# One load moved to another queue, two subtractions moved to GpSimd, and a first load split over two queues

## The diff under test

The load of `lora_a` moves from the ScalarE queue, where it was second, to the SyncE queue, behind the four loads of `lora_b`. The first load of x (group 0, left columns) becomes two transfers of 64 images each, one on each of the two queues. The effective weight of the first two parts in the order (3 and 0) is written to SBUF, into the space of `w_nat`, and GpSimd makes their low parts from there; the other two stay in PSUM and VectorE makes their low parts. TensorE's waits ahead of the context bias and of the first large product follow the new owners.

```diff
--- before.py
+++ after.py
@@ -49,6 +49,8 @@
     SPLIT_COL = WIN * CHUNKS[1][1] - PAD
     AHEAD = 5
     ORDER = (3, 0, 1, 2)
+    BY_POOL = ORDER[:2]
+    BY_DVE = ORDER[2:]
     LANDED = 16
     assert N == P and OUT_CH == C and NL * RANK == P and M == L == BANK == 512 and CG * WIN == SQ
     assert PER_BANK == KT * WIN
@@ -151,7 +153,8 @@
         lora_ps = sem("lora_ps")
         weff_ready = sem("weff_ready")
         wt_hi_ready = sem("wt_hi_ready")
-        wt_lo_ready = sem("wt_lo_ready")
+        wt_lo_pool = sem("wt_lo_pool")
+        wt_lo_dve = sem("wt_lo_dve")
         xt_ready = sem("xt_ready")
         conv_ps = sem("conv_ps")
         conv_ready = sem("conv_ready")
@@ -180,6 +183,16 @@
             picked = row.rearrange("p (j w t s) -> p t j s w", w=WIN, t=KT, s=WIN)[:, lt]
             return copy(slots, picked)
 
+        def load_first(queue, images):
+            queue.dma_start(xp[images, 0:CG, PAD:PAD + SPLIT_COL], x[images, 0:CG, 0:SPLIT_COL]
+                            ).then_inc(x_left_in[0], LANDED)
+
+        def weff(lt):
+            return w_nat[:, lt, :] if lt in BY_POOL else ps_y[:, lt, :]
+
+        def low_part(subtract, lt):
+            return subtract(wt_lo[:, lt, :], weff(lt), wt_hi[:, lt, :].bitcast(F32), ALU.subtract)
+
         def repeat_toep(copy, a):
             return copy(toep[a * SQ:(a + 1) * SQ], toep[0:SQ])
 
@@ -191,13 +204,14 @@
             for q in range(QUADS):
                 sp.dma_start(b_nat[q * SQ:(q + 1) * SQ].rearrange("j i k r -> j i (k r)"),
                              lora_b[2 * q:2 * q + 2].rearrange("i (j k) r -> j i (k r)", j=SQ)).then_inc(b_in, LANDED)
+            sp.dma_start(a_nat[:], lora_a.rearrange("i r l -> (i r) l")).then_inc(a_in, LANDED)
 
             def load_half(g, side):
                 cols = (slice(0, SPLIT_COL), slice(SPLIT_COL, L))[side]
                 sp.dma_start(xp[:, g * CG:(g + 1) * CG, PAD + cols.start:PAD + cols.stop], x[:, g * CG:(g + 1) * CG, cols]
                              ).then_inc((x_left_in, x_right_in)[side][g], LANDED)
 
-            load_half(0, 0)
+            load_first(sp, slice(0, P // 2))
             load_half(0, 1)
             for t in range(MT):
                 sp.dma_start(w_nat[:, t, :], ffn_w[t * P:(t + 1) * P, :]).then_inc(w_in[t], LANDED)
@@ -277,6 +291,9 @@
                 pool.wait_ge(xt_ready, len(CHUNKS) * (g + 1))
                 if g == 0:
                     add_bias(g, 0)
+                    for i, lt in enumerate(BY_POOL):
+                        pool.wait_ge(wt_hi_ready, i + 1)
+                        low_part(nc.gpsimd.tensor_tensor, lt).then_inc(wt_lo_pool, 1)
                     c_lo(g, 0)
                     c_lo(g, 1)
                     add_bias(g, 1)
@@ -293,11 +310,11 @@
         @block.scalar
         def _(act):
             act.dma_start(cond_nat[:], cond).then_inc(cond_in, LANDED)
-            act.dma_start(a_nat[:], lora_a.rearrange("i r l -> (i r) l")).then_inc(a_in, LANDED)
             act.dma_start(ctxw_nat[:], ctx_w).then_inc(ctxw_in, LANDED)
             act.wait_ge(lw_zero, 1)
             act.dma_start(lw_rows[0:P:SQ, :], lora_weights.rearrange("(q i) -> q i", q=QUADS)).then_inc(lw_in, LANDED)
             act.dma_start(chan_nat[:], chan_bias.rearrange("(g o) -> g o", o=CG)).then_inc(chan_in, LANDED)
+            load_first(act, slice(P // 2, P))
 
             def load_x(g):
                 act.dma_start(xp[:, g * CG:(g + 1) * CG, PAD:PAD + L], x[:, g * CG:(g + 1) * CG, :]
@@ -349,7 +366,7 @@
                                ps_conv[:, a, :].rearrange("p (w n) -> p w n", n=SQ)).then_inc(conv_ready_act, 1)
             for i, lt in enumerate(ORDER):
                 act.wait_ge(weff_ready, i + 1)
-                nc.scalar.copy(wt_hi[:, lt, :], ps_y[:, lt, :]).then_inc(wt_hi_ready, 1)
+                nc.scalar.copy(wt_hi[:, lt, :], weff(lt)).then_inc(wt_hi_ready, 1)
             for g in range(GROUPS):
                 for o in range(CG):
                     c_hi(g, o)
@@ -407,7 +424,10 @@
             def turn(g, i):
                 lo, hi = CHUNKS[i]
                 if g < 2:
-                    dve.wait_ge((x_left_in if i < 2 else x_right_in)[g], LANDED)
+                    if i < 2:
+                        dve.wait_ge(x_left_in[g], LANDED * (2 if g == 0 else 1))
+                    else:
+                        dve.wait_ge(x_right_in[g], LANDED)
                 elif i == 0:
                     dve.wait_ge(x_in[g - 2], LANDED)
                 if g == 0:
@@ -450,12 +470,11 @@
             dve.wait_ge(lora_taken, KT)
             for i, lt in enumerate(ORDER):
                 dve.wait_ge(wnat_ps, i + 1)
-                nc.vector.tensor_tensor(ps_y[:, lt, :], ps_y[:, lt, :], lora_t[:, lt, :], ALU.add
+                nc.vector.tensor_tensor(weff(lt), ps_y[:, lt, :], lora_t[:, lt, :], ALU.add
                                         ).then_inc(weff_ready, 1)
-            for i, lt in enumerate(ORDER):
-                dve.wait_ge(wt_hi_ready, i + 1)
-                nc.vector.tensor_tensor(wt_lo[:, lt, :], ps_y[:, lt, :], wt_hi[:, lt, :].bitcast(F32), ALU.subtract
-                                        ).then_inc(wt_lo_ready, 1)
+            for i, lt in enumerate(BY_DVE):
+                dve.wait_ge(wt_hi_ready, len(BY_POOL) + i + 1)
+                low_part(nc.vector.tensor_tensor, lt).then_inc(wt_lo_dve, 1)
             dve.wait_ge(bias_ps, 2)
             add_chan(1, GROUPS)
             turn(1, 2)
@@ -522,7 +541,12 @@
                         pe.wait_ge(lo_ready, n + 1)
                     for i, lt in enumerate(ORDER):
                         if n == 0 and c is ct_hi:
-                            pe.wait_ge(wt_hi_ready if w is wt_hi else wt_lo_ready, i + 1)
+                            if w is wt_hi:
+                                pe.wait_ge(wt_hi_ready, i + 1)
+                            elif lt in BY_POOL:
+                                pe.wait_ge(wt_lo_pool, BY_POOL.index(lt) + 1)
+                            else:
+                                pe.wait_ge(wt_lo_dve, BY_DVE.index(lt) + 1)
                         mm = nc.tensor.matmul(ps_y[:, bank, cols], c[:, n % CG, lt * P:(lt + 1) * P], w[:, lt, cols],
                                               start=(i == 0 and c is ct_hi and w is wt_hi),
                                               stop=(i == KT - 1 and c is ct_lo))
@@ -575,11 +599,10 @@
                     mm = nc.tensor.transpose(ps_y[:, lt, t * P:(t + 1) * P], w_perm[:, t, lt * P:(lt + 1) * P], ident[:])
                 mm.then_inc(wnat_ps, 1)
             convolve(1, 0)
-            pe.wait_ge(wt_lo_ready, 1)
+            pe.wait_ge(weff_ready, len(BY_POOL))
             for g in range(1, GROUPS):
                 mm = context_bias(g)
             mm.then_inc(bias_ps, 1)
-            pe.wait_ge(wt_lo_ready, 2)
             for g in range(GROUPS - 1):
                 for o in range(CG):
                     if g == 0 and o == QUADS - 1:
```

## What the kernel has to compute

```python
# x: (128, 32, 512); cond: (128, 128); 4 groups of 8 channels, 9 taps
conv = conv_general_dilated(x, weight, strides=(1,), padding=[(4, 4)], feature_group_count=4)
c = conv + (cond @ c_weight.T)[:, :, None] + bias[None, :, None]
h = einsum('bsd,nrd->nbsr', c, lora_A)                      # 8 adapters of rank 16
lora = einsum('nbsr,nor->bso', h, lora_B * (2.0 * lora_weights)[:, None, None])
out = x + c @ W.T + ffn_bias + lora
```

## The kernel as it stood

| | before |
|---|---|
| median of 3 runs | 138.56 us (138.52 to 138.71) |
| profiled execution | 137.58 us, its span 135.8 us |
| TensorE matmul (PE) busy | 127.8 us, 94% of the span |
| VectorE (DVE) busy | 68.1 us, 50% |
| ScalarE (ACT) busy | 34.3 us, 25% |
| GpSimd (POOL) busy | 82.8 us, 61% |
| DMA | 27.28 MB, mean 201 GB/s |

### Profiler output for the unedited kernel

How to read it: one execution, slowest core, us unless ns; L and a number is a source line. 1 busy time by engine, 2 the same in 40 slices (tenths; PEclk the granted TensorE clock), 3 DMA queues, 4 the chain that set the end, 5 groups by cost and what they waited for, 6 DMA issues and landing times.

```text
span 135.8 us, 2919 instructions
## 1 busy us (share of the span) xinstructions
PE 127.8 (94%) x1207; PEld 91.8 (68%) x1207; DVE 68.1 (50%) x104; ACT 34.3 (25%) x64; POOL 82.8 (61%) x65
## 2 busy tenths in 40 slices
PE   2599999899999999899999999999999999999992
PEld 2443555488568887684765888865856888888891
DVE  3668499989253232494732722993626232224231
ACT  0656939445200009400000067000000156000000
POOL 2200742099999999999995059969950099900000
DMA  3999998583799999995066589240168559223052
GB/s 91 245 367 376 361 342 217 134 209 96 181 368 284 284 296 217 392 408 211 0 153 157 182 203 303 92 154 0 43 148 258 141 139 330 84 104 154 0 206 103
DMA packets 17325, 27.28 MB, mean 201 GB/s; under 512 B 1664, under 2 KB 6432, under 8 KB 17312
## 3 DMA queue, kind: packets, MB, share of 16 engines
q1 hardware_dynamic: 14880, 22.56, 55.6%
q10 hardware_dynamic: 2432, 4.54, 10.1%
HBM read 10.31 MB, written 8.39 MB: 138 GB/s over the span
## 4 chain that ended last, share of the span: by engine, by line
PE 64%; POOL 21%; DMA 5%; DVE 3%; SPq 2%; ACTq 1%; issue 1%; ACT 0%; DVEq 0%
PE ps_y L526 48%; POOL xp L267 12%; PE ps_conv L513 10%; POOL ct_lo L272 8%; PE ps_conv L561 4%; DMA ct<-conv 3%; DMA lw_rows<-_L_ffn_lora_weights_dram 3%; PE ps_y L513 2%; SPq L216 2%; DVE conv L431 2%; DVE bt L391 1%; ACT ct_hi L310 0%; DVE lw_wide L383 0%; ACTq L297 0%; ACTq L296 0%
## 5 line engine op out<-in xcount | busy, mean ns | idle before, releaser
L272 POOL TENSOR_TENSOR ct_lo<-ct,ct_hi 128x512 fp32r<-128x512 f32 x32 | 40.6, 1321 | 20.7 <-ACT ct_hi L310 20.6
L442 DVE TENSOR_TENSOR xp<-ps_y,xp 128x512 f32<-128x512 f32 x31 | 21.3, 686 | 43.8 <-PE ps_y L526 43.8
L267 POOL TENSOR_TENSOR xp<-xp,ffn_bias_rows 128x1024 f32<-128x1024 f32 x16 | 38.1, 2437 | 4.1 <-DMA ffn_bias_rows<-in_L_ffn_bias_dram 2.8
L310 ACT CAST ct_hi<-ct 128x512 fp32r<-128x512 f32 x32 | 19.2, 620 | 70.4 <-DMA ct<-conv 69.6
L526 PE MATMUL ps_y<-wt_hi,ct_hi 128*128 128x512 f32 (+1 forms) x132 | 35.2, 389 | 0.5 <-DVE wt_lo L457 0.5
L526 PE MATMUL ps_y<-wt_hi,ct_lo 128*128 128x512 f32 (+1 forms) x132 | 34.6, 384 | 0.5 <-POOL ct_lo L272 0.5
L526 PE MATMUL ps_y<-wt_lo,ct_hi 128*128 128x512 f32 (+1 forms) x132 | 34.5, 383 | 0.0
L526 PEld LDWEIGHTS ps_y<-wt_hi,ct_hi 128*128 128x128 f32 x132 | 24.0, 188 | 9.4 <-issue 4.2
L526 PEld LDWEIGHTS ps_y<-wt_hi,ct_lo 128*128 128x128 f32 x132 | 24.3, 188 | 5.8 <-POOL ct_lo L272 0.9
L526 PEld LDWEIGHTS ps_y<-wt_lo,ct_hi 128*128 128x128 f32 x132 | 24.4, 188 | 5.0
L513 PE MATMUL ps_conv<-xt,toep 32*32 32x512 f32 x672 | 24.4, 598 | 0.0
(11 more groups left out here) (48 smaller groups left out, 38.4 us busy)
## 6 DMA issues: line engine op xcount, KB each, us to landing
ct<-conv SPq DMA_DIRECT2D x64, 128.0 KB, 3.2
out_dram<-xp SPq DMA_DIRECT2D x15, 512.0 KB, 3.4
xp<-in_x_dram ACTq DMA_DIRECT2D x2, 2048.0 KB, 13.1
xp<-in_x_dram SPq DMA_DIRECT2D x2, 1040.0 KB, 8.3
xp<-in_x_dram SPq DMA_DIRECT2D x2, 1008.0 KB, 10.1
w_nat<-in_L_ffn_W_dram SPq DMA_DIRECT2D x4, 256.0 KB, 7.5
b_nat<-in_L_ffn_lora_B_dram SPq DMA_DIRECT2D x4, 64.0 KB, 3.1
a_nat<-in_L_ffn_lora_A_dram ACTq DMA_DIRECT2D x1, 256.0 KB, 3.7
```

Source lines behind the costliest of these rows:

```text
L267: nc.gpsimd.tensor_tensor(part, part, ffn_bias_rows[:].unsqueeze(1).to_broadcast([P, 2, M]), ALU.add).then_inc(xres_ready, 1)
L272: nc.gpsimd.tensor_tensor(ct_lo[:, o, :], ct[:, o, :], ct_hi[:, o, :].bitcast(F32), ALU.subtract).then_inc(lo_ready, 1)
L310: nc.scalar.copy(ct_hi[:, o, :], ct[:, o, :]).then_inc(hi_ready, 1)
L442: nc.vector.tensor_tensor(row, ps_y[:, n % QUADS, :], row, ALU.add).then_inc(y_ready, 1)
```

## Expected

TensorE was taken to bound the kernel, so only an earlier first large product pays. The terms, -0.1 (weights) + 0 + 0 = -0.1 us, gave about 138.45 us, range 137.9 to 139.1.

## Measured

Run time went up by 2.0%.

| | before | changed |
|---|---|---|
| median, measured together | 138.54 us | 140.82 us (140.11 to 141.23) |
| ratio | | 1.020, 95% interval 1.0151 to 1.0248 |
| profiled execution | 137.58 us, span 135.8 | 141.23 us, span 139.4 |
| TensorE matmul busy | 127.8 us | 129.8 us |
| VectorE busy | 68.1 us | 66.6 us |

The interval leaves no doubt that the kernel is slower; whether by more or less than 2% it doesn't say. The profiled execution of the kernel before was about 1 us faster than its median, so differences between the two profiles come out larger than 2.28 us.

A forecast was written before the change was run, and what follows sets the result against it.

The forecast's parts named there:

- may delay x by up to 0.7 us, which the slack of 1.4 us takes: First load of x: A's bytes may delay it up to 0.7 us; transposes end at 12.00, the convolution starts at 13.38.
- TensorE fills the time from the first large product on: TensorE is almost without a gap from its first product at 26.99 us; only an earlier start of it pays.
- A behind B: Load of A, now behind B: estimated to land at 6.3 to 7.0 us, its first permuted quarter needed at 7.74.
- its strongest way to a slower kernel: A lands after 7.3 us amid x's transfers, LoRA products start 0.6 us late, all behind them moves: 139.15 us.
- the earlier weights: LoRA weights' load issues about 0.45 us sooner, but VectorE copies toep until 5.59 us, so about 0.1 us gained.
- the low parts by GpSimd: Two subtractions in GpSimd's idle time, ending near 25.6 us; VectorE gains 1.2 us, but the first product waits: worth 0.

## Looking back

### Why the prediction was wrong

The prediction was 138.45 us, with a range of 137.9 to 139.1; the kernel took 140.82 us.

**The main cause.** Each of the two transfers of x's first load fills 64 neighbouring partitions, one half of SBUF (the on-chip memory), and with the load cut so the DMA engines move little over half as many bytes in a microsecond. From 7 to 11 us the changed kernel moved 203 GB/s, the kernel before 365, with the DMA engines equally busy. The kernel before with this split alone took 139.92 us, ratio 1.0202, and the changed kernel with the load undivided 137.87 us, ratio 1.0023. With both halves on one queue it was as slow (140.13 us); with the two queues kept and the load cut by channels, or with the even images on one and the odd on the other, it was level with the kernel before (137.88 us both, 365 GB/s both). So the cause is neither the second queue nor the number of partitions, but that they lie side by side. Whether it is their place in SBUF or that of the same images in DRAM no run separates; that each load of W, an unbroken 256 KB of DRAM written to all 128 partitions, moved at the full rate (0.39 MB from 12 to 13 us in the kernel before) speaks for SBUF.

The Trainium skill, page "SBUF — State Buffer", section "Door 1: The DMA port swizzle", says that DMA reaches SBUF through 16 ports, that partitions 0 to 63 cover only the 8 even ones and 64 to 127 the 8 odd ones, and gives 196 GB/s for 64 partitions against 328 for 128. The rates here agree with that in proportion (203 to 224 against 365 GB/s); from 6.5 to 7.0 us, with the first half under way, the changed kernel still moved 337 GB/s, above what the page gives for 64 partitions. In the section "Can I just issue two DMAs to hit both halves?" it says that two such transfers in flight together were only 6% faster than a single one. The trace agrees: on two queues (203 GB/s) the load was no faster than on one (214). The same section closes with "The only way to hit all 16 ports is one transfer spanning all 128 partitions"; here transfers of 64 alternate partitions reached 365 GB/s, which fits the port formula of the page, though not that sentence taken literally.

**The step that failed: "may delay x by up to 0.7 us, which the slack of 1.4 us takes".** It counted only the bytes of A (the load of `lora_a`) pushed ahead of x, and put the cut of the load itself at nothing, taking for granted that it keeps its rate. The bytes of A cost 0.13 us (transposes of x at 9.69 us instead of 9.56 with A moved and the load whole); the cut cost the rest. The delay was 2.74 us (transposes from 9.56 to 12.30 us), more than the slack, and the convolution started 1.43 us late (14.88 against 13.45).

**A second cost that the sum had no term for.** The move that releases the first high part took 4.90 us instead of 3.57, another 1.33 us. The two together, 1.43 + 1.33 = 2.76, are the delay of the first large product (26.99 to 29.74 us). With the split alone the first high part came 2.23 us later and the span grew by 2.0 us. A likely reason, which no run tested by itself, is that the late load pushes the loads behind it into the time of the move. While it was under way the kernel before moved 161 GB/s (23 to 25 us) and the changed kernel 215 (25 to 27 us):

```profile
23.00:25.00 2.00, 2.00 (x75) 1.06 (x63) 2.00 (x4) 1.70 (x3) 0.00 (x0) 1.00 0.64 161
```

```profile
25.00:27.00 2.00, 2.00 (x64) 0.79 (x44) 1.89 (x4) 1.21 (x3) 2.00 (x3) 1.00 1.01 215
```

**Right: TensorE fills the time from the first large product on.** What delays that product comes out at the end. From its start to the end of the span took 108.6 to 108.8 us in the profiles of the kernel before and of five variants, whether it started at 26.99 us (before), 27.53 (load whole) or 29.22 (split alone). Only the changed kernel took longer, 109.7 us; the 1 us more goes with a lowered clock in that execution, told below, and isn't part of this sum.

**Right: A behind B (the loads of `lora_b`) lands in time.** The prediction named a late A as its strongest way to a slower kernel. Its load took 3.2 us from its issue at 3.08 us, and the LoRA products started at 7.38 us, waiting for B's transpose. So the named risk wasn't the one that came true. The margin is thin, though: with the load cut by channels A took 3.94 us, ScalarE, which scales it, waited 0.75 us for it, and the LoRA products started at 7.67 us, still ahead of the 7.78 of the kernel before.

**Mis-sized: the earlier weights, worth 0.1 us.** The LoRA products started 0.40 us earlier (7.78 to 7.38), since the copy of the weights on VectorE took 0.16 us instead of 0.49. That isn't shown to come of the move of A: with the split alone, and A on its old queue, the copy took 0.16 us as well. In the changed kernel this is hidden behind x. In the kernel with the load undivided the convolution did start 0.94 us earlier, at 12.51 us, but the move of its rows took 5.10 us, with DMA at 243 GB/s from 21 to 23 us where the kernel before had 216. The total didn't move (1.0023, interval 0.9988 to 1.0057).

**Right: the low parts by GpSimd are worth 0.** GpSimd's two subtractions took 2.51 us and ended 2.19 us before the high part that the first product waits for (27.51 and 29.70 us). VectorE's busy time fell from 68.1 to 66.6 us and bought nothing. The place of A and the low parts weren't timed apart, so what each is worth alone, or whether they cancel, stays open below the interval of half a per cent.

### What to carry to other kernels

When a load is cut in two, ask which partitions of SBUF each piece fills, and not only how many bytes and which queue. Cut along a free dimension, or deal the partitions out in turn, so that each piece still spreads over all of SBUF. Look at the DMA share and the rate together: a full share at a fallen rate says that the packets are slow, and another queue didn't help here. A load that arrives late can cost time twice, at its reader and, it seems, through the transfers queued behind it.

### What the runs showed that was not expected

The clock fell in the profiled execution of the changed kernel. The windows view around its first large product, before it and from it on (the third column from the right is the granted clock):

```profile
24.00:29.70 5.70, 3.94 (x102) 2.01 (x70) 4.60 (x8) 2.83 (x5) 3.51 (x3) 1.00 0.87 199
29.70:34.10 4.40, 4.36 (x12) 3.48 (x13) 1.12 (x1) 2.98 (x5) 4.33 (x3) 0.61 0.72 175
```

TensorE had waited 1.80 us for `ct_hi` just before, and the granted clock then averaged 0.61, so part of the stretch ran at the lower level (1.2 GHz). The first twelve matmuls, which took 2.85 us before (26.99 to 29.84), took 4.45 (29.74 to 34.19). That belongs to this execution and isn't needed for the loss: the three other runs of the changed kernel had a granted clock of 1.0 and spans of 138.3 to 139.1 us, against 139.4 in this one and 135.8 for the kernel before.

A mean granted clock of 0.986 to 0.988 over the span turned up in one run each of the changed kernel, of the split alone, of the load undivided, of the split by channels and of the alternate images, each time in the slowest run of that kernel (141.23, 141.09, 138.46, 138.87 and 138.78 us). In the 32 runs of the kernel before that were timed beside the experiments it was never under 0.997. Only one of these runs has a trace, so what leads to it stays open.

The eight matmuls of the LoRA product took anything from 5.24 us (load undivided) to 6.41 us (split alone) in the profiles, 5.66 in the kernel before and 6.34 in the changed one, though the clock column reads 1.00 there each time. The first of them start 0.86 us apart and the last 0.43 in the kernel before. When they speed up differs from profile to profile, and why wasn't tried.
